# A graph network on one core: the edge-count matrix built from products of one-hot matrices, tile by tile

## The chip, the cores and the metric

One core of a Trainium2 chip runs the whole program; its inputs lie in HBM. The metric is the device time of one execution in microseconds. TensorE (PE) does matrix products, ScalarE (ACT), VectorE (DVE) and GpSimd (POOL) the elementwise work, and transfers between HBM and SBUF are issued by SP, ACT and POOL into queues that the core's 16 DMA engines serve. The granted clock (PEclk) is the share of TensorE's full speed that the chip allows.

## The reference

A graph has N = 6250 nodes with 128 features and 106250 edges, sorted by destination. Four graph layers follow each other; each combines the rows of a node's sources, then applies linear layers, norms and a residual:

```
agg = jax.ops.segment_sum(h[src], dst, num_segments=n)
...
summed = jax.ops.segment_sum(msg, row, num_segments=n)
...
msg_sum = jax.ops.segment_sum(x[src], dst, num_segments=n)
...
neigh = jax.ops.segment_max(msg, dst, num_segments=N)
...
neigh2 = jax.ops.segment_sum(msg2, dst, num_segments=N) / jnp.maximum(deg, 1.0)[:, None]
```

The first of these lines is computed three times, the second and third once each (the second with the edges turned round). These five sums are one product each with the same 6250 x 6250 matrix that holds, for each pair of nodes, how many edges run between them. The kernel builds this matrix, `counts`, once, as bf16 in HBM, together with its transpose `turned`.

## The kernel before

**Tiling.** Destinations are cut into NBLK = 10 chunks of BLK = 625 columns, sources into 50 tiles of TN = 125 rows, which lie on the partitions. A panel is one chunk of destinations by SUBJ = 5 source tiles, NSUB = 10 panels to a chunk, 100 panels to the matrix. In HBM a chunk of `counts` is laid out for 128 partitions with 640 columns for each source tile, so that a panel load takes 128 rows of 3200 bf16 values.

**Build (first stage).** ACT fills the ten chunks of `counts` with zeros (`zero_piece`). DVE (`dve_build`, 104 groups of 8 x 128 edges) compares each edge's key with the keys of its neighbours, which SP loads as shifted rows (`keys_in`), and so finds how often an edge occurs and where its count goes; POOL (`pool_build`, L825) writes the counts into HBM by 832 scatters of single elements. ACT loads the panels that are complete (`load_panel`, L417), and PE (`pe_first_dense`) multiplies each with three bf16 parts of x (L516) and transposes it (L522). ACT copies the transposed tiles out of PSUM (L730) and stores them to `turned` (L735). On the same queue as the keys, SP writes zeros to `shares`, a second matrix of the last layer (`blank_part`, 70 transfers of 128 rows). Between, DVE prepares the columns of shares (`dve_share_columns`, L949).

**Four passes.** The other four products with the matrix (`pe_dense`, L594) read it again from HBM: `sp_cast_panels` loads 100 panels a pass, from `counts` in passes 1, 2 and 4 and from `turned` in pass 3, into NPAN = 4 buffers of PAN. ACT and DVE (`act_casts`, `dve_casts`) turn each into 32-bit values in one of NCAST = 3 slots, and PE multiplies it with two parts of the features, in 20 matmuls. SP loads into a buffer when the cast four panels back is done:

```
                    sp.wait_ge(*cast_done(last))
                c, s = divmod(u, NSUB)
                if n == 3:
                    sp.dma_start(turned_panel[u % NPAN], turned[c:c + 1, :, s * TW:(s + 1) * TW].rearrange(
                        "a p f -> (a p) f")).then_inc(panel_in[u % NPAN], 16)
                else:
                    sp.dma_start(panel[u % NPAN].rearrange("p j d -> p (j d)"),
                                 piece(counts, c)[:, s * SUBJ * CJ:(s + 1) * SUBJ * CJ]
                                 ).then_inc(panel_in[u % NPAN], 16)
```

ACT also copies 15 blocks of zeros into `shares` around pass 1 (`blank_slices`), and POOL scatters the shares into it (L855), which begins near the end of the build.

**Last stage.** `sp_pool_rows` stores pooled rows to `table` (L1536, 125 partitions, 5 runs of 128 values each), POOL gathers them per edge (L405), PE reads panels of `shares`, and the result goes to `out` in the same form as to `table` (L1886).

Each engine runs its own program in order; semaphores tie them. There is no planner for what the change touches: the order is that of the loops. DMA names in the trace are destination<-source; buffers that share memory show under one name (a count tile lies in BB, the stages of turned tiles in PAN or X, one-hot rows in XP).

Of the kernel before, what the change touches and what calls it, by code (L numbers as in the profile page):

```python
# [5 lines left out]
N = 6250  # L6
E = 106250
# [22 lines left out]
NTURN = 4  # L30
KEYW = 8192.0
SPARE_GAP = 32
LAG_FIRST, LAG_FALL, LAG_LEAST = 18.0, 3.0, 2.0
KRW = GE + 256
NEAR = 255
KRS = GE - 128 + NEAR
# [4 lines left out]
ZBUILT = 7  # L41
ZEROS_AT = {"dense1": (1,) * 10, "taken1": 5, "dense2": (0,) * 10}
# [13 lines left out]
def build_program(nc, a, out):  # L56
# [3 lines left out]
    with ctx:  # L60
# [9 lines left out]
        key_rows = nc.dram_tensor("key_rows", [G, KRW], F32).ap()  # L70
        counts = nc.dram_tensor("counts", [NBLK + 1, CPIECE], BF16).ap()
# [5 lines left out]
        counts_flat = counts.rearrange("c (e o) -> (c e) o", o=1)  # L77
# [4 lines left out]
        def sb_with(name, shape, also, dt=F32R):  # L82
# [5 lines left out]
        X, CX = sb_with("X", ([128, N],), "CX")  # L88
        HH, XH = sb_with("HH", ([128, 6400],), "XH")
# [8 lines left out]
        panel = [PAN[:, :].bitcast(BF16)[:, u * SUBJ * CJ:(u + 1) * SUBJ * CJ].rearrange("p (j d) -> p j d", j=SUBJ)  # L98
                 for u in range(NPAN)]
        turned_panel = [w.rearrange("p j d -> p (j d)")[:, 0:TW] for w in panel]  # L100
        turned_tile = [w.rearrange("p (j d) -> p j d", j=SUBJ) for w in turned_panel]
        stage = [X[:, :].bitcast(BF16)[:, u * TW:(u + 1) * TW].rearrange("p (t k n) -> p t k n", t=TPB, n=TN)
                 for u in range(NTURN)]
        XP2F, CP = sb_with("XP2", ([128, 3200],), "CP")
        XP2 = XP2F[:, :].bitcast(BF16)
        xpart = [HH[:, 0:3200].bitcast(BF16).rearrange("p (j f) -> p j f", f=D),
                 HH[:, 3200:6400].bitcast(BF16).rearrange("p (j f) -> p j f", f=D),
                 XP2.rearrange("p (j f) -> p j f", f=D)]
# [17 lines left out]
        zneed_i = sb("zneed_i", [1, G], I32)  # L126
# [13 lines left out]
        val_slot = [sb(f"val_slot{b}", [128, GT], BF16) for b in range(2)]  # L140
# [6 lines left out]
        pneed_i, limits = plan_row[:, 0:G].bitcast(I32), plan_row[:, G:G + NBLK]  # L147
# [3 lines left out]
        gneed_f, gneed_i = plan_more[:, 0:NBLK], plan_more[:, NBLK:2 * NBLK].bitcast(I32)  # L151
# [42 lines left out]
        row_h = DEG[0:G, 848:848 + KRW].bitcast(I32)
        src_h = DEG[0:G, 2128:2128 + KRW].bitcast(I32)
        row_i = row_h[:, 128:128 + GE]
        prev_i = row_h[:, 127:127 + GE]
        key_row = DEG[0:G, 3408:3408 + KRW]
        row_pen = DEG[0:G, 4688:4688 + GE]

        in_sums = DEG[0:TN, 5728:5728 + NBLK * NBLK * TPB].rearrange("p (c j) -> p c j", c=NBLK)
# [5 lines left out]
        KR = [BB[:, b * KRW:b * KRW + KRS] for b in range(2)]  # L207
# [8 lines left out]
        lo_gap = BB[:, 2560:2560 + T]  # L216
        lo_spare = BB[:, 2560 + T:2560 + 2 * T]
        hi_gap = BB[:, 2560 + 2 * T:2560 + 3 * T]
        key_e = BB[:, 2560 + 3 * T:2560 + 4 * T]
        equal_to = BB[:, 2560 + 4 * T:2560 + 4 * T + 384].bitcast(BF16)  # L220
        left = [AA[:, b * 640:(b + 1) * 640].rearrange("p (j f) -> p j f", f=D) for b in range(2)]
# [10 lines left out]
        turn_ps = [PS[:, 2048 + 512 * m:2048 + 512 * m + 320].bitcast(BF16).rearrange("p (k n) -> p k n", n=128)  # L232
# [17 lines left out]
        setup_done = sem("setup_done")  # L250
# [4 lines left out]
        general_used = sem("general_used")  # L255
        pen_out = sem("pen_out")
        source_zero = sem("source_zero")
        zero_out = [sem(f"zero_out{b}") for b in range(2)]
        zeroed = sem("zeroed")
        plan_ready = sem("plan_ready")  # L260
        key_done = sem("key_done")
        key_out = sem("key_out")
        kr_in = [sem(f"kr_in{b}") for b in range(2)]
        kr_used = sem("kr_used")
        slot_chain = sem("slot_chain")
        place_chain = sem("place_chain")
        slot_ready = sem("slot_ready")
# [227 lines left out]
        def pe_first_dense(pe):  # L495
# [34 lines left out]
            for b in range(2):  # L530
                chunk(0, b)
# [2224 lines left out]
```

## Time and profile before

| | |
|---|---|
| median of 3 runs | 4142.99 us (4138.83 to 4152.0) |
| the profiled execution | 4123.12 us, its span 4121.1 us |
| build | 0 to about 1299 us |
| pass 1, 2, 3, 4 | 1305 to 1686, 1732 to 2073, 2104 to 2433, 2479 to 2818 us |
| last stage | 2818 to 4121 us |
| mean granted clock of TensorE | 0.912 |

The span runs from the first to the last instruction; 2.0 us of the profiled execution lie outside it. The stages are cut where the first and last matmul of L594 in each pass stand.

### The profile page before, as it was taken

The numbers are of one execution on the slowest core, as the hardware profiler recorded it, in microseconds if no ns is written. First come the engines' busy times: TensorE is split into PE (matmuls) and PEld (weight loads), VectorE is DVE, ScalarE is ACT, GpSimd is POOL, SyncE is SP. The second block draws the span as 40 slices with busy tenths as digits, with TensorE's granted clock in tenths as the row PEclk, the third lists the DMA queues.
The fourth block names the chain that finished last, engine by engine and source line by source line (L and its number), as shares of the span: only waits on it lengthen the run. The fifth ranks groups of instructions, "written<-read, shape, count | busy, mean of one in ns | idle before, by whom it ended". The sixth has DMA issues, their size and how long they took to land.

```text
span 4121.1 us, 62989 instructions
## 1 busy us (share of the span) xinstructions
PE 3097.7 (75%) x20849; PEld 2706.6 (66%) x20849; DVE 2216.3 (54%) x5844; ACT 1752.3 (43%) x3473; POOL 2479.9 (60%) x2510
## 2 busy tenths in 40 slices
PE   0004887555457799689979999997479989899998
PEld 0003665444346798589969988996467777777776
DVE  6866666666663543478862235454334444444446
ACT  0002555333236455467775545555233333333321
POOL 3677777776744444355555666552677777777740
PEclk9999998777778899899989989998679999999999
DMA  9999999899864899967748855872447777777765
GB/s 370 381 367 363 360 366 347 312 356 364 322 243 156 264 342 324 332 235 270 264 123 292 266 187 187 267 257 87 130 139 242 257 242 263 261 245 261 246 236 176
DMA packets 299609, 1102.74 MB, mean 268 GB/s; under 512 B 95681, under 2 KB 108256, under 8 KB 284113
## 3 DMA queue, kind: packets, MB, share of 16 engines
q1 hardware_dynamic: 154694, 740.02, 50.7%
q10 hardware_dynamic: 64778, 303.80, 19.8%
q0 software_dynamic: 79872, 55.32, 5.7%
q8 instruction: 175, 2.87, 0.3%
q14 instruction: 90, 0.73, 0.1%
HBM read 810.91 MB, written 337.16 MB: 279 GB/s over the span
## 4 chain that ended last, share of the span: by engine, by line
PE 38%; POOL 22%; DMA 19%; issue 10%; DVE 4%; ACT 4%; ACTq 1%; POOLq 1%; DVEq 0%; SPq 0%
PE PS L594 23%; POOL PAN L405 19%; DMA counts<-SSB 9%; PE PS L516 5%; DMA PAN<-counts 4%; DMA BB<-key_rows 4%; POOL counts L825 3%; PE PS L1606 2%; PE PS L522 2%; DMA counts<-val_slot,idx_slot 2%; PE PS L572 1%; DVE CX L470 1%; ACT CX L460 1%; PE PS L1240 1%; ACT ST L1348 1%
## 5 line engine op out<-in xcount | busy, mean ns | idle before, releaser
L855 POOL DMA_INDIRECT shares<-dst_f,spare x832 | 844.3, 1015 | 776.5 <-DMA shares<-dst_f,spare 543.6
L825 POOL DMA_INDIRECT counts<-val_slot,idx_slot x832 | 811.9, 976 | 375.4 <-issue 279.2
L405 POOL DMA_INDIRECT PAN<-table,src_i x832 | 811.0, 975 | 342.9 <-issue 269.7
L516 PE MATMUL PS<-PAN,HH 125*128 125x375 bf16 x2000 | 362.8, 305 | 638.7 <-DMA PAN<-counts 638.7
L516 PEld LDWEIGHTS PS<-PAN,HH 125*128 125x128 bf16 x2000 | 180.0, 101 | 680.4 <-issue 510.1
L730 ACT ACTIVATE X<-PS 125x625 bf16<-125x625 bf16 x500 | 345.1, 692 | 491.1 <-PE PS L522 484.8
L594 PE MATMUL PS<-CX,XH 125*128 125x376 f32 x2000 | 470.1, 317 | 69.3 <-ACT CX L460 42.7
L594 PE MATMUL PS<-CX,XL 125*128 125x376 f32 x2000 | 463.2, 314 | 0.0
L1692 ACT ACTIVATE BB<-PAN,ew 128x128 f32<-128x128 f32 x832 | 254.2, 388 | 442.5 <-DMA PAN<-table,src_i 442.5
L470 DVE CAST CX<-PAN 125x3125 fp32r<-125x3125 bf16 x80 | 230.9, 2886 | 274.5 <-PE PS L594 235.8
L594 PEld LDWEIGHTS PS<-CX,XH 125*128 125x128 f32 x2000 | 317.2, 197 | 73.4 <-issue 39.7
L594 PE MATMUL PS<-CP,XH 125*128 125x376 f32 (+1 forms) x1330 | 306.3, 312 | 14.7 <-ACT CP L460 7.9
L594 PEld LDWEIGHTS PS<-CX,XL 125*128 125x128 f32 x2000 | 316.8, 196 | 0.0
L1024 DVE SCALAR_TENSOR_TENSOR ST<-BB,spare 128x255 bf16<-128x255 f32 x624 | 262.0, 483 | 82.5 <-DMA BB<-key_rows 72.5
L460 ACT ACTIVATE CX<-PAN 125x3125 fp32r<-125x3125 bf16 x80 | 224.4, 2812 | 186.6 <-PE PS L594 107.1
L594 PE MATMUL PS<-CP,XL 125*128 125x376 f32 (+1 forms) x1330 | 302.3, 309 | 0.0
L1606 PE MATMUL PS<-PAN,HH 125*128 125x375 f32 (+1 forms) x1000 | 292.4, 442 | 1.5 <-issue 1.5
L1606 PE MATMUL PS<-XP,HH 125*128 125x375 f32 (+1 forms) x1000 | 282.9, 430 | 13.8 <-DVE HH L1798 13.1
L949 DVE SCALAR_TENSOR_TENSOR DEG<-DEG 128x127 bf16 (+1 forms) x832 | 267.8, 354 | 8.9
L1785 DVE TENSOR_TENSOR DEG<-DEG,PS 128x375 f32<-128x375 f32 (+1 forms) x180 | 85.7, 480 | 320.1 <-PE PS L1606 320.1
L1758 DVE TENSOR_TENSOR_SCAN BB<-BB,PS 128x1024 f32<-128x1024 f32 x104 | 243.4, 2341 | 15.8 <-PE PS L1574 15.3
L470 DVE CAST CP<-PAN 125x3125 fp32r<-125x3125 bf16 x53 | 158.6, 2992 | 170.8 <-PE PS L594 146.7
(317 smaller groups left out, 6048.7 us busy)
## 6 DMA issues: line engine op xcount, KB each, us to landing
PAN<-counts SPq DMA_DIRECT2D x300, 800.0 KB
shares<-SSB SPq DMA_DIRECT2D x70, 1600.0 KB
counts<-SSB ACTq DMA_DIRECT2D x10, 8000.0 KB, 35.0
PAN<-counts ACTq DMA_DIRECT2D x100, 800.0 KB
XP<-shares SPq DMA_DIRECT2D x50, 1600.0 KB
PAN<-shares SPq DMA_DIRECT2D x50, 1600.0 KB
turned<-X ACTq DMA_DIRECT2D x100, 781.2 KB
PAN<-turned SPq DMA_DIRECT2D x100, 781.2 KB
```

What stands on the lines that cost most here:

```text
L405: nc.gpsimd.indirect_dma_start(out=gbuf[g % 2][:, k, :], out_offset=None, in_=source, in_offset=bass.IndirectOffsetOnAxis(ap=src_i[:, t:t ...
L460: last = nc.scalar.activation(cast_tile(v), cast_source(v), ACT.Copy)
L470: nc.vector.tensor_copy(cast_tile(v), cast_source(v)).then_inc(cast_dve, 1)
L516: nc.tensor.matmul(dense_ps[b][h], xpart[part][0:TN, s * SUBJ + j, :], panel[u % NPAN][0:TN, j, lo:lo + w], start=(s == 0 and j == 0 and p ...
L594: last = nc.tensor.matmul(wide_ps[b][h][:, 0:w], halves[part][0:TN, s * SUBJ + j, :], cast_tile(v)[:, j, lo:lo + w], start=(s == 0 and j = ...
L730: nc.scalar.activation(stage[u % NTURN][0:TN, t, :, :], turn_ps[m][0:TN, :, 0:TN], ACT.Copy, accum_out=in_sums[:, s, bass.ds(i * (2 * TPB) ...
L825: nc.gpsimd.indirect_dma_start(out=counts_flat, out_offset=bass.IndirectOffsetOnAxis(ap=idx_slot[b][:, k:k + 1], axis=0), in_=val_slot[b][ ...
L855: nc.gpsimd.indirect_dma_start(out=shares_flat, out_offset=bass.IndirectOffsetOnAxis(ap=share_at[:, t:t + 1], axis=0), in_=share[:, t:t + ...
L949: last = nc.vector.scalar_tensor_tensor(out=share_junk[:, k * 128:k * 128 + 2 * HALO + 1], in0=half_key[:, bass.ds(lo, 2 * HALO + 1)], sca ...
L1024: last = nc.vector.scalar_tensor_tensor(out=junk[k], in0=KR[b][:, k * 128:k * 128 + NEAR], scalar=key_e[:, at(k, 1)], in1=mask[:, :], op0= ...
L1606: last = nc.tensor.matmul(part_ps[h], h_rows[0:TN, c * SUBJ + j, :], wpanel[u % NWP][0:TN, j, lo:lo + w], start=(j == 0), stop=(j == SUBJ ...
L1692: last = nc.scalar.activation(weighed[:, k, :], gbuf[g % 2][:, k, :], ACT.Copy, scale=ew[:, g * GT + k:g * GT + k + 1])
```

## The change

A tile is now 125 destinations by all 6250 sources. Edges are sorted by destination, so the edges of ND = 5 neighbouring destinations lie in a window of WIN = 128 edges; 25 windows make a tile. POOL fetches the windows (20 gathers, all before the tiles start), and keys of each edge (its destination within the window with the source tile, and the source within its tile) are turned to lie on the partitions. For each window DVE writes two one-hot matrices, 128 edges by 125 and by 5 x 50 = 250, in bf16; PE multiplies them (L526), which gives the counts of 5 destinations; ACT copies four such products at a time from PSUM into the count tile. PE then multiplies the count tile with the three parts of x and a column of ones in one matmul per source tile (L543), and transposes it (L545); ACT copies the transposed parts into a stage. SP stores the count tile to `counts` and the stage to `turned`, with the zeros of `shares` between. The zeros of `counts`, the keys, the scatters and the panel loads of the build are gone. `counts` is laid out by tiles, and the passes load panels from this layout, 125 partitions of 5 x 625 values; the casts put them into the order that `pe_dense` reads.

```diff
+ND = 5
+NTILE = N // TN
+BPT = TN // ND
+BPC = BLK // ND
...
+HOTW = 256
+HOT_SIZES = (4, 4, 4, 4, 4, 4, 1)
...
-        counts = nc.dram_tensor("counts", [NBLK + 1, CPIECE], BF16).ap()
+        counts = nc.dram_tensor("counts", [NTILE, 128, N], BF16).ap()
...
+        panel = [PAN[:, :].bitcast(BF16)[:, u * SUBJ * CJ:u * SUBJ * CJ + TW] for u in range(NPAN)]
...
+        count_tile = [w.rearrange("p (j d) -> p j d", d=TN) for w in
+                      (BB[0:TN, 0:TW].bitcast(BF16), BB[0:TN, 3200:3200 + TW].bitcast(BF16))]
+        stage = [w.rearrange("p (s f) -> p s f", s=NBLK) for w in
+                 (PAN[0:TN, 0:TW].bitcast(BF16), PAN[0:TN, 3200:3200 + TW].bitcast(BF16))]
...
-        def load_panel(eng, n, of, i, b, s):
-
-            u = b * NSUB + s
-            eng.wait_ge(panel_used, i * (2 * NSUB) + (NBLK * NSUB * n + u + 1))
-            eng.dma_start(panel[u % NPAN].rearrange("p j d -> p (j d)"),
-                          piece(of, i * 2 + b)[:, s * SUBJ * CJ:(s + 1) * SUBJ * CJ]).then_inc(panel_in[u % NPAN], 16)
...
-                    sp.dma_start(turned_panel[u % NPAN], turned[c:c + 1, :, s * TW:(s + 1) * TW].rearrange(
-                        "a p f -> (a p) f")).then_inc(panel_in[u % NPAN], 16)
+                    sp.dma_start(panel[u % NPAN][0:TN, :], turned[c, 0:TN, s * TW:(s + 1) * TW]
+                                 ).then_inc(panel_in[u % NPAN], 16)
                 else:
-                    sp.dma_start(panel[u % NPAN].rearrange("p j d -> p (j d)"),
-                                 piece(counts, c)[:, s * SUBJ * CJ:(s + 1) * SUBJ * CJ]
+                    sp.dma_start(panel[u % NPAN][0:TN, :].rearrange("p (t f) -> p t f", t=TPB),
+                                 counts[c * TPB:(c + 1) * TPB, 0:TN, s * BLK:(s + 1) * BLK].rearrange("t p f -> p t f")
...
+            def bundle(t, m):
+
+                g = t * NHOT + m
+                ring, to = hot_slot(t, m)
+                pe.wait_ge(hot_ready, g + 1)
+                if g > 1:
+                    pe.wait_ge(hot_kept, g - 1)
+                for k in range(HOT_SIZES[m]):
+                    last = nc.tensor.matmul(to[:, k, 0:ND * NTILE], hot[:, ring, k, 0:TN],
+                                            hot[:, ring, k, 128:128 + ND * NTILE], start=True, stop=True)
+                last.then_inc(hot_full, 1)
...
+                for k in range(SUBJ):
+                    j = s * SUBJ + k
+                    nc.tensor.matmul(agg_wide, count_tile[t % 2][:, j, :], x_wide[0:TN, j, :], start=(j == 0),
+                                     stop=False)
+                    last = nc.tensor.transpose(turn_ps[n % 2][0:TN, k, 0:TN], count_tile[t % 2][:, j, :],
+                                               ident_h[0:TN, 0:TN])
+                last.then_inc(turns_full, 1)
...
-        def zero_piece(act, c):
-
-            zeros = SSB[:, 0:1000].bitcast(BF16).unsqueeze(1).to_broadcast([128, CROW // 2000, 2000])
-            act.dma_start(counts[c:c + 1, 0:128 * CROW].rearrange("a (p r f) -> (a p) r f", p=128, f=2000),
-                          zeros).then_inc(zero_out[c % 2], 16)
...
+            def keep_bundle(t, m):
+
+                g = t * NHOT + m
+                act.wait_ge(hot_full, g + 1)
+                if m == 0 and t > 1:
+                    act.wait_ge(agg_made, t - 1)
+                    act.wait_ge(tile_out[t % 2], 16 * (t // 2))
+                n, first = HOT_SIZES[m], 4 * m
+                nc.scalar.activation(
+                    count_tile[t % 2].rearrange("p j (k d) -> p k j d", d=ND)[:, first:first + n, :, :],
+                    hot_slot(t, m)[1][:, 0:n, 0:ND * NTILE].rearrange("p k (j d) -> p k j d", d=ND), ACT.Copy
+                ).then_inc(hot_kept, 1)
...
+            def keep_turns(t, s):
+
+                n = t * NSUB + s
+                act.wait_ge(turns_full, n + 1)
+                if s == 0 and t > 1:
+                    act.wait_ge(turned_out[t % 2], 16 * (t // 2))
+                nc.scalar.activation(stage[t % 2][:, s, :].rearrange("p (k n) -> p k n", k=SUBJ),
+                                     turn_ps[n % 2][0:TN, :, 0:TN], ACT.Copy).then_inc(turns_kept, 1)
...
-            def keys_in(i, b):
-                sp.wait_ge(kr_used, i * 2 + (b + 1))
-                row = key_rows[bass.ds(i * 2 + b, 1), 1:1 + KRS]
-                sp.dma_start(KR[b], bass.AP(row.tensor, row.offset, [[1, 128], [1, KRS]])).then_inc(kr_in[b], 16)
...
+            def store_tile(t):
+                sp.wait_ge(hot_kept, NHOT * (t + 1))
+                sp.dma_start(counts[t, 0:TN, :], count_tile[t % 2].rearrange("p j d -> p (j d)")
+                             ).then_inc(tile_out[t % 2], 16)
+
+            def store_turned(t):
+                sp.wait_ge(turns_kept, NSUB * (t + 1))
+                sp.dma_start(turned[:, 0:TN, t * BLK:(t + 1) * BLK].rearrange("s p f -> p s f"), stage[t % 2]
+                             ).then_inc(turned_out[t % 2], 16)
...
+            blanks = 0
+            for t in range(NTILE + 1):
+                if t < NTILE:
+                    store_tile(t)
+                if t:
+                    store_turned(t - 1)
+                while blanks < min(10 * ZBUILT, (t + 1) * 10 * ZBUILT // NTILE):
+                    blank_part(*divmod(blanks, 10))
+                    blanks += 1
...
-                for k in range(GT):
-                    nc.gpsimd.indirect_dma_start(
-                        out=counts_flat, out_offset=bass.IndirectOffsetOnAxis(ap=idx_slot[b][:, k:k + 1], axis=0),
-                        in_=val_slot[b][:, k:k + 1], in_offset=None).then_inc(counted[b], 16)
...
+            def window(k, c):
+                nc.gpsimd.indirect_dma_start(
+                    out=win_to[k][:, c, :], out_offset=None, in_=pairs,
+                    in_offset=bass.IndirectOffsetOnAxis(ap=first_i[0:BPC, k, c:c + 1], axis=0)).then_inc(win_rest[k] if c else win_first[k], 16)
...
-                for k in range(GT):
-                    last = nc.vector.scalar_tensor_tensor(
-                        out=junk[k], in0=KR[b][:, k * 128:k * 128 + NEAR], scalar=key_e[:, at(k, 1)], in1=mask[:, :],
-                        op0=ALU.is_equal, op1=ALU.mult, accum_out=acc[b][:, k:k + 1])
...
+                for k in range(HOT_SIZES[m]):
+                    nc.vector.tensor_scalar(hot[:, ring, k, 0:TN], iota_h[:, 0:TN], p_cols(c)[:, at + k:at + k + 1], None,
+                                            ALU.is_equal)
+                    last = nc.vector.tensor_scalar(hot[:, ring, k, 128:128 + ND * NTILE], iota_h[:, 0:ND * NTILE],
+                                                   q_cols(c)[:, at + k:at + k + 1], None, ALU.is_equal)
+                last.then_inc(hot_ready, 1)
...
+                nc.vector.tensor_reduce(out=agg_rows[t % 2], in_=agg_ps3.rearrange("p (q f) -> p f q", q=3), axis=AX.X,
+                                        op=ALU.add).then_inc(agg_kept, 1)
```

SP's program in the build, before: `key_rows` are the keys, `SSB` holds zeros, `in_..._half` are edges for the shares.

```order
L771 DMA BB<-key_rows 128x1151 x2
L782 DMA shares<-SSB 128x4x800
L792 DMA DEG<-in_dst_half 128x1084
L792 DMA DEG<-in_src_half 128x1084
L792 DMA DEG<-in_ew_half 128x1084
L771 DMA BB<-key_rows 128x1151 x2
```

In the change, the same place: the first tiles' stores.

```order
L826 DMA DEG<-in_ew_half 128x1084
L816 DMA counts<-BB 125x6250
L811 DMA shares<-SSB 128x4x800
L816 DMA counts<-BB 125x6250
L821 DMA turned<-PAN 125x10x625
L811 DMA shares<-SSB 128x4x800
```

The key loads are gone; for each tile there is a store of the count tile and one of the stage, both with 125 partitions, and one or two of the 70 zero transfers, in one queue.

SP's program from the end of the build over the passes to the last stage, before:

```order
L771 DMA BB<-key_rows 128x1151 x2
L491 DMA PAN<-counts 128x3200 x200
L488 DMA PAN<-turned 128x3125 x100
L491 DMA PAN<-counts 128x3200 x100
L1536 DMA table<-DEG 125x5x128 x10
L1875 DMA BB<-start_penalty 128x1024 x2
```

And in the change:

```order
L821 DMA turned<-PAN 125x10x625
L811 DMA shares<-SSB 128x4x800 x2
L821 DMA turned<-PAN 125x10x625
L500 DMA PAN<-counts 125x5x625 x200
L497 DMA PAN<-turned 125x3125 x100
L500 DMA PAN<-counts 125x5x625 x100
L1574 DMA table<-DEG 125x5x128 x10
L1913 DMA BB<-start_penalty 128x1024 x2
```

The number and the order of the panel loads is kept; each now has 125 partitions, and those of `counts` five pieces of 625 values for each. The stores to `table` behind them are as before.

## Rows read from the trace of the kernel before

**Rows 1.** Page: span, busy time by engine, DMA share in 40 slices.

```profile
span 4121.1 us, 62989 instructions
PE 3097.7 (75%) x20849; PEld 2706.6 (66%) x20849; DVE 2216.3 (54%) x5844; ACT 1752.3 (43%) x3473; POOL 2479.9 (60%) x2510
DMA  9999999899864899967748855872447777777765
```

**Rows 2.** Windows: us, busy us of PE, PEld, DVE, ACT, POOL, granted clock, DMA share, GB/s.

```profile
0.00:110.00 110.00, 2.07 (x10) 1.32 (x10) 72.93 (x198) 0.00 (x0) 44.52 (x46) 1.00 0.98 371
110.00:1299.00 1189.00, 610.21 (x5730) 475.31 (x5730) 750.96 (x3962) 418.27 (x1055) 799.27 (x821) 0.86 0.91 334
1305.00:1686.00 381.00, 332.01 (x2175) 324.58 (x2175) 171.40 (x89) 189.14 (x103) 177.95 (x181) 0.93 0.87 297
1732.00:2073.00 341.00, 324.64 (x2173) 318.98 (x2172) 281.81 (x118) 236.11 (x633) 177.18 (x184) 0.97 0.73 261
2104.00:2433.00 329.00, 313.42 (x2081) 305.27 (x2080) 114.20 (x212) 206.01 (x204) 205.15 (x176) 0.98 0.76 247
2479.00:2818.00 339.00, 331.36 (x2212) 319.14 (x2211) 167.79 (x170) 193.58 (x124) 194.71 (x202) 0.99 0.72 236
2818.00:4121.00 1303.00, 1100.36 (x6187) 902.09 (x6185) 594.96 (x943) 442.24 (x1227) 813.87 (x835) 0.91 0.63 215
```

**Rows 3.** Chain of waits: total us, times, longest us.

```profile
PE PS L516 <- DMA PAN<-counts: 638.7, 12, 341.0
```

**Rows 4.** Chain that ended last, inside pass 3: start us, us, what.

```profile
2173.24 28.93 PE PS L594 x200
```

**Rows 5.** Windows of four stretches, columns as in rows 2.

```profile
24.00:28.00 4.00, 0.24 (x4) 0.14 (x4) 3.79 (x6) 0.00 (x0) 0.00 (x0) 1.00 1.02 411
100.00:200.00 100.00, 0.00 (x0) 0.00 (x0) 84.54 (x315) 0.00 (x0) 63.42 (x65) 1.00 1.01 380
2887.00:2890.00 3.00, 0.58 (x3) 0.39 (x3) 1.24 (x3) 0.28 (x1) 0.00 (x0) 0.68 0.36 107
4096.00:4106.00 10.00, 5.85 (x34) 5.69 (x33) 8.10 (x29) 1.70 (x6) 0.00 (x0) 0.69 0.36 110
```

**Rows 6.** Timeline of SP's queue at the end.

```profile
4088.14 26.70 SPq L1886 DMA_DIRECT2D out<-BB  x7
```

**Rows 7.** DMA queue 0, then groups of transfers on queues SPq and ACTq.

```profile
q0 software_dynamic: 79872, 55.32, 5.7%
PAN<-counts SPq DMA_DIRECT2D x300, 800.0 KB
shares<-SSB SPq DMA_DIRECT2D x70, 1600.0 KB
PAN<-turned SPq DMA_DIRECT2D x100, 781.2 KB
shares<-blank ACTq DMA_DIRECT2D x15, 3200.0 KB, 15.1
table<-DEG SPq DMA_DIRECT2D x10, 312.5 KB
out<-BB SPq DMA_DIRECT2D x10, 312.5 KB
```

**Rows 8.** Lines (busy us, mean ns), then timelines of POOL and DVE (start us, us).

```profile
L730 ACT ACTIVATE X<-PS 125x625 bf16<-125x625 bf16 x500 | 345.1, 692 | 491.1 <-PE PS L522 484.8 <-issue 4.1 <-ACT X L730 0.5
L949 DVE SCALAR_TENSOR_TENSOR DEG<-DEG 128x127 bf16 (+1 forms) x832 | 267.8, 354 | 8.9
L1700 ACT ACTIVATE BB<-PS 128x1024 f32<-128x1024 f32 x104 | 105.9, 1018 | 252.6 <-PE PS L1582 248.2 <-issue 4.4
L1038 DVE TENSOR_SCALAR hi_i<-hi_f 128x8 int32<-128x8 f32 x104 | 18.9, 182 | 0.0
...
56.60 1.28 POOL L825 DMA_INDIRECT counts<-val_slot,idx_slot  x1 [43.08 <-DVE idx_slot L1046]
...
1202.11 0.59 DVE L871 TENSOR_SCALAR BB<-DEG 128x832 int32<-128x832 int32 x1 [12.23 <-DMA counts<-val_slot,idx_slot]
```

More of the change, by code:

```diff
@@ L215, in build_program @@
                   for w in (XP2F[:, :], PAN[:, 3200:6400])]
[L216 to L221, printed above, removed]
+        lo_spare, lo_gap, hi_gap = (tail[:, k * T:(k + 1) * T] for k in range(3))
         PS = ctx.enter_context(nc.psum_tensor("PS", [128, 4096], F32))
@@ L538, in add_own, with hot_slot @@
-        def add_own(to, tile):
-            for t in range(TPB):
-                h, lo = (0, t * TN) if t < 3 else (1, t * TN - HALF)
-                for part in range(3):
-                    last = nc.tensor.matmul(to[h][:, lo:lo + TN],
-                                            xpart[part][0:TN, tile(t), :].rearrange("p a f -> p (a f)"),
-                                            ident_h[0:TN, 0:TN], start=False, stop=(part == 2 and t in (2, 4)))
-            return last
+        def hot_slot(t, m):
+            return (t * NHOT + m) % HOT_RING, hot_ps[(t * NHOT + m) % 2]
@@ L959, in dve_share_places @@
             lo_at, hi_at = wide(lo_gap), wide(hi_gap)
-            temps = [wide(BB[:, j * T:(j + 1) * T]) for j in range(3)]
+            temps = [wide(XP2F[:, j * T:(j + 1) * T]) for j in range(3)]
             spare_at = wide(lo_spare)
@@ new lines, in dve_build @@
+            nc.vector.memset(x_wide[0:TN, :, 3 * D:3 * D + 1], 1.0)
+            dve.wait_ge(first_row, 1)
+            for c in range(NBLK):
+                placed_after(dve, nc.vector.scalar_tensor_tensor(
+                    out=spare[0:BPC, :], in0=first_ps, scalar=thr[:, c:c + 1], in1=ones[0:BPC, 0:1].to_broadcast([BPC, T]),
+                    op0=ALU.is_lt, op1=ALU.mult, accum_out=first_f[0:BPC, 2, c:c + 1]))
+            placed_after(dve, nc.vector.tensor_scalar(first_f[0:BPC, 3, :], first_f[0:BPC, 2, :], 1.0, 0.0, ALU.subtract,
+                                                      ALU.max))
@@ new lines, in dve_build @@
+            placed_after(dve, nc.vector.tensor_copy(iota_h[:, :], iota_f[:, :]))
+            dve.wait_ge(first_at, 1)
+            chosen(0, 1)
+            dve.wait_ge(x_in, 16)
+            for s in range(3):
+                split_x(s)
+            first_temps = [PAN[0:BPC, 5120 + WIN * k:5120 + WIN * (k + 1)].unsqueeze(1) for k in range(2)]
+            keys(0, 1, first_temps)
+            chosen(1, NBLK)
+            for s in range(3, 6):
+                split_x(s)
+            dve.wait_ge(keys_kept, 1)
@@ L2616, in _ @@
             nc.tensor.transpose(PS[0:G, 128:256], most, ident[:, :]).then_inc(lohi_ps, 1)
+            for lo, hi in ((0, 512), (512, T)):
+                last = nc.tensor.matmul(first_ps[:, lo:hi], ones[0:1, 0:BPC], dst_f[0:1, lo:hi], start=True, stop=True)
+            last.then_inc(first_row, 1)
             pe.wait_ge(lohi_done, 2)
@@ L2626, in _ @@
             load_flag(pe)
-            either(pe, lambda: pe_first_dense(pe), lambda: pe_general(pe, 0))
+            either(pe, lambda: pe_build(pe), lambda: pe_general(pe, 0))
             def usual_rest():
```

627 lines of the change are left out of this document (288 added, 339 removed).

## Prediction

> **What bounds the kernel now.** I read the page's first parts, then one table of windows by stage, then the chain and the waits inside the stages, and last the DMA groups. The span is 4121.1 us; TensorE (PE) is busy 75% of it and no other engine over 60%, while the DMA row stands at 9 in the first twelve slices but two [rows 1]. The stages read differently [rows 2]. In the build (110 to 1299) PE works 610 us of 1189 and the DMA engines are 0.91 busy: the zeros of `counts` and `shares`, the scatters, the panels and the turned tiles fill them, and PE waits 638.7 us for counts panels, 341.0 of them at once at the start [rows 3]. In the four passes PE is busy 313 to 332 us of 329 to 381, at granted clocks of 0.93 to 0.99, with DMA shares of 0.72 to 0.87; the chain inside a pass is PE alone, 28.93 us for ten panels of 200 matmuls [rows 4]. So a panel has 2.89 us to come in before PE waits for it. The last stage, 1303 us, has nothing of the counts matrix in it. The build therefore is the only stage the change aims at; but the change also rewrites the form of all 400 panel loads, which today are hidden.
>
> **What the order shows.** Every store of the build and every panel load of the passes leaves SP with 125 partitions where it had 128. The rows have a price for that. Transfers with 128 partitions and runs of 3200 bytes or more move 411 GB/s at a share of 1.02 (24 to 28 us), and 380 GB/s at 1.01 in a stretch that also holds zeros and scatters (100 to 200 us). Stores with 125 partitions, `out<-BB` and `table<-DEG`, 125x5x128 in runs of 512 bytes, move 110 GB/s (4096 to 4106) and 107 GB/s (2887 to 2890), both at a share of 0.36 [rows 5]. Two thirds of the engines idle, so short runs alone are not what limits them (that would keep all engines busy). It is not a wait for one transfer after the other either: the rate holds for ten microseconds, 1.1 MB, while SP issues seven `out<-BB` of 312.5 KB from 4088.14 on [rows 6], so more than one lay in the queue. Stores as such are not slow: the zeros are stores too.
>
> The Trainium skill, "DMA: Bandwidth & Descriptors", section "Why a DMA increments its semaphore by 16 and not by 1", gives a rule: a transfer uses the largest number of engines up to 16 that divides the slowest dimension of both sides, the lowest-numbered ones, loads and stores alike; 125 gives 5. The share of 0.36 agrees roughly (5 of 16 is 0.31); no run here shows a load of 125 partitions. By this rule alone, 5/16 of 411 is 128 GB/s for everything, and the sum below would be 1632 + 6 + 2441 + 129 + 40 + 1303 + 2 = about 5550 us.
>
> **Price of a 125-partition transfer.** Low end: 107 GB/s, the lower row, though with shorter runs than the new ones. High end: 0.36 of the engines at the rate a unit of share gives in the 128-partition row, 411/1.02 x 0.36 = 145 GB/s. For runs of 6250 and 12500 bytes I take the middle, 126; for runs of 1250 bytes, nearer to the 512 of the row, a third of the way, 120. Loads are priced as the stores, since the share goes with the partitions and not with the direction in the rows there are.
>
> **Build, per tile of 125 destinations (50 tiles).** Removed: zeroing `counts`, key rows, 832 scatters, 100 panel loads, turned stores with 128 partitions. Added on the DMA queue: `counts<-BB` 125x6250, 1,562,500 bytes at 126: 12.4 us; `turned<-PAN` 125x10x625, 1,562,500 bytes in 1250-byte runs at 120: 13.0 us; and the zeros of `shares` that stay, 70 of 1600 KB over 50 tiles [rows 7], 1.4 x 1.638 MB at 380 GB/s: 6.0 us, on all engines and so also on the few that carry the stores. Sum 31.4 us.
>
> The engines have less. PE: the old build ran 100 panels of 12,500 columns in 610 us, 0.49 ns a column [rows 2]; a tile is 25x250 + 50x385 + 50x125 + some 600 = 32,400 columns, 15.8 us at the granted clock of 0.86 there, 27 if the clock falls to its lower level (1.2 GHz, 0.50), so below 31.4 either way. ACT: six copies of 1000 PSUM columns at 1018 ns and ten of 625 at 692, 13 us, about 14 with the small ones. DVE: 25 pairs of one-hot compares, 125 and 250 columns. The nearest rows are tensor_scalar with 8 columns, 182 ns, and 832 columns, 590 ns: along that line 240 + 302 ns, 13.5 us for 25; only the slope gives 4.6 us. With some 18 share columns a tile at 354 ns, 6.4 us, and one reduction under 0.6 us: 11 to 20 us [rows 8]. All of this lies under the stores, since SP's queue holds two tiles (two count tiles, two stages); were the stores free, DVE, PE and ACT would set a pace of 16 to 20 us.
>
> Start: today the first scatter issues at 56.6 us [rows 8]; the new chain adds ten compares over 832 columns (6 us or more), two dependent rounds of gathered windows, transposes, and the split of x. I take about twice that, 110 us (bounds 60 and 150). Build: 110 + 50 x 31.4 = 1680 us, against 1305 before. So what the 639 us wait gave back is taken by the stores.
>
> **Passes.** 300 panels `PAN<-counts` 125x5x625, 781,250 bytes at 120: 6.51 us each, 1953 us; 100 `PAN<-turned` 125x3125 at 126: 6.20 us, 620 us. PE needs 2.89 a panel, casts about as much (under 3 us on alternating engines): both are hidden now, even at half the clock (5.8 us). SP waits for a cast four panels back, so four loads are in flight; the same few engines carry all four, which is why more in flight does not help. To this the 15 `shares<-blank` of 3200 KB [rows 7], 3.28 MB at 380: 8.6 us each, 129 us. The share scatters now fall into the passes: queue q0's 5.7% of the span is 235 us for three groups of 832; a third is 78, at least nothing; I take 40. The gaps between passes today (46, 31 and 46 us, between the stretches of [rows 2]) cost nothing more, because the loads of the next pass run ahead in four panel buffers and three casts, some 46 us of loading. First panel after the build: 6 us, as from 1299 to 1305.
>
> **Sum.** 1680 + 6 + 1953 + 620 + 129 + 40 + 1303 (last stage, unchanged) + 2 outside the span (4123.1 to 4121.1) = 5733, forecast **5730 us**. The profiled execution, 4123.1, lies 20 us (0.5%) under the median of the runs, 4143, and a result may lie as far from the sum. Bounds: all at 107 GB/s, 150 start, 78 for scatters: build 150 + 50 x 35.2 = 1910, passes 400 x 7.30 = 2920, with 6, 129 and 1305 together 6350. All at 145, 60 start, no scatters: 60 + 50 x 27.6 = 1440, 400 x 5.39 = 2155, together 5035.
>
> **Rivals.**
> A, the other side: **the new transfers spread over nearly all engines**, and the 0.36 belongs to those particular stores. Then the build goes at the engines' pace, 110 + 50 x 18 + one tile or two of tail (60) = 1070, the passes stay 1513 (1305 to 2818), and the whole is 1070 + 6 + 1513 + 1303 + 2 = 3894 us. It decides at a panel in about 4.3 us, 180 GB/s: there the 1742 us left for 400 panels bring the time back to 4123. For it: the new stores are large and contiguous. Against: two different 125-partition stores at the same 0.36 and 107 to 110 GB/s, and none faster. Chance 0.06.
> B, **only stores are narrow**, loads take all engines: build 1680, passes as before, 1680 + 6 + 1513 + 1303 + 2 = 4504 us. For it: no load of 125 partitions in the rows. Against: the narrowness goes with partitions in all rows. Chance 0.06.
> C, **short runs are the cause**, not partitions: 12,500-byte and 6250-byte runs would go at 400 and the 1250-byte ones at 107: per tile 3.9 + 14.6 + 6.0 = 24.5, build 1335; 300 x 7.30 = 2190 and about 330 + 31 for the turned pass; with 6, 129, 40 and 1305 about 5370 us. Against it the share. Chance 0.04.
>
> **Numbers.** The forecast 0.84, A 0.06, B 0.06, C 0.04. A tells faster, with 0.01 left over for anything landing within 0.3% (the runs of before lie from 4138.8 to 4152.0, so less than 0.3% can't be told from no change); all else is slower: faster 0.06, same 0.01, slower 0.93. The range leaves out A, B and the outer ends of the bounds, which need both prices at their ends together: 5250 to 6200; C lies in it.
>
> **What the new profile would show.** The first turned panels and counts panels: windows inside a pass with a DMA share near 0.36 and 107 to 130 GB/s, PE busy about 45%, PE and the casts waiting for `PAN<-counts` and `PAN<-turned`, passes of 600 to 750 us, the turned one shortest. In the build: PE waiting for ACT, ACT for `counts<-BB` and `turned<-PAN` to land, 31 us between tiles, some share above 0.36 for the zeros. The last stage at 1303 us. I would be wrong if passes stay near 340 us (A or B), if the build's tiles come every 16 to 20 us with DVE the engine without idle time (A), or if the turned pass alone keeps its 329 us (C).

## The result and the profile after

The change takes 6017.41 us (median of 10 runs, 5951.38 to 6103.92) against 4141.24 us (10 runs, 4123.35 to 4152.0): ratio 1.4429, interval [1.4392, 1.4466]. The forecast was 5730 us in a range of 5250 to 6200: slower, as forecast, and inside the range, 5% above the point. The executions of the change fall into two groups, and the ratio is that of the faster one, whose median is 5975.44 us. The profiled execution of the change is one of its longer ones (6096.84 us, span 6095.1), so sizes below are also read from a second profiled execution of the same code, `e_same`, with 5970.64 us.

Windows by stage of the change, columns as in rows 2: build, pass 1, the gap after it, passes 2, 3 and 4, last stage.

```profile
110.00:1836.00 1726.00, 866.05 (x6494) 737.76 (x6494) 774.34 (x4319) 747.32 (x989) 17.13 (x18) 0.75 0.44 159
1836.00:2624.00 788.00, 461.54 (x2180) 433.26 (x2180) 174.39 (x91) 192.07 (x106) 387.23 (x400) 0.73 0.43 142
2624.00:2688.00 64.00, 19.25 (x58) 10.97 (x58) 18.05 (x36) 22.20 (x36) 0.00 (x0) 0.62 0.84 282
2688.00:3444.00 756.00, 473.12 (x2174) 446.44 (x2174) 286.12 (x121) 239.15 (x634) 344.58 (x360) 0.75 0.34 107
3476.00:4072.00 596.00, 409.95 (x2087) 381.82 (x2086) 114.32 (x219) 207.12 (x205) 44.64 (x41) 0.83 0.33 130
4116.00:4780.00 664.00, 447.09 (x2226) 411.40 (x2224) 168.56 (x172) 193.95 (x125) 0.00 (x0) 0.82 0.33 115
4780.00:6095.00 1315.00, 1102.81 (x6171) 903.16 (x6171) 593.56 (x941) 441.99 (x1227) 819.12 (x832) 0.91 0.63 213
```

Against [rows 2] every stage that moves the counts matrix is longer, and in each the DMA share has fallen, from 0.91 to 0.44 in the build and from 0.72 to 0.33 in pass 4. A longer stage with idle transfer engines is the sign to see. The last stage, 1315 against 1303, has kept its share. The clock was granted at 0.73 to 0.83 in the passes, 0.93 to 0.99 before: PE now stops between panels.

The same view of four stretches inside the stages: between two groups of zeros in the build, during one, in pass 4 and in pass 3.

```profile
880.00:904.00 24.00, 14.00 (x116) 11.97 (x114) 14.30 (x84) 11.40 (x15) 0.00 (x0) 0.86 0.32 113
906.00:910.00 4.00, 0.00 (x0) 0.00 (x0) 0.00 (x0) 0.00 (x0) 0.00 (x0) 0.50 1.01 388
4200.00:4700.00 500.00, 325.43 (x1539) 300.25 (x1540) 113.70 (x60) 131.74 (x53) 0.00 (x0) 0.80 0.33 117
3600.00:4000.00 400.00, 275.68 (x1389) 257.52 (x1389) 55.53 (x42) 117.19 (x48) 0.00 (x0) 0.82 0.32 133
```

Stores and loads with 125 partitions all stand at 0.32 to 0.33, as the stores of [rows 5] stood at 0.36; the zeros, with 128, at 1.01 and 388 GB/s in the same queue. Runs of 1250 bytes move 117 GB/s (pass 4), runs of 6250 bytes 133 (pass 3).

The chain of waits of the change (total us, times, longest us), the rows that answer to [rows 3]:

```profile
PE PS L543 <- ACT PAN L763: 773.2, 46, 20.2
DVE CX L479 <- DMA PAN<-counts: 665.5, 49, 27.6
ACT PAN L763 <- DMA turned<-PAN: 624.4, 46, 21.2
ACT BB L752 <- DMA counts<-BB: 187.6, 42, 7.9
```

In the build PE waits for ACT's copies, and ACT for the two stores; 50 tiles come every 34 us (32.8 in `e_same`). In the passes the casts wait for panels. And SP's queue in the build (start us, us of issue):

```profile
876.75 28.75 SPq L811 DMA_DIRECT2D shares<-SSB  x1
905.54 2.39 SPq L816 DMA_DIRECT2D counts<-BB  x1
907.98 2.38 SPq L821 DMA_DIRECT2D turned<-PAN  x1
910.39 29.73 SPq L811 DMA_DIRECT2D shares<-SSB  x2
```

SP sits 28 to 30 us on the issue of one or two transfers of zeros, each of which itself moves in some 4 us. The first two windows of the group above show what happens meanwhile: a share of 0.32 while SP sits (880 to 904 us) and 1.01 right after (906 to 910). So the zeros do not fill the idle engines; narrow and wide take turns. What holds the issue back is not in the rows.

### The profile page after: what moved, and what is told of

It is laid out like the page before. It is cut to its first block, busy times and chain, and to the rows that moved or that the text cites. A ratio compares the mean times of both kernels' runs of the same rounds, so it can differ in the third digit from the quotient of the medians.

```text
span 6095.1 us, 59001 instructions
## 1 busy us (share of the span) xinstructions
PE 3845.5 (63%) x21633; PEld 3371.7 (55%) x21633; DVE 2249.2 (37%) x6179; ACT 2092.2 (34%) x3413; POOL 1653.8 (27%) x1695
## 3 DMA queue, kind: packets, MB, share of 16 engines
q0 software_dynamic: 55808, 57.64, 3.7%
## 4 chain that ended last, share of the span: by engine, by line
DMA 36%; SPq 30%; POOL 13%; issue 6%; ACT 5%; PE 4%; DVE 4%; ACTq 1%; another core or an unknown queue 0%; POOLq 0%; DVEq 0%
DMA PAN<-counts 21%; SPq L811 18%; POOL PAN L416 13%; SPq L500 10%; DMA PAN<-turned 8%; DMA turned<-PAN 6%; SPq L816 2%; PE PS L1644 1%; ACT CX L469 1%; SPq L821 1%; ACT CP L469 1%; ACT CX L466 1%; ACTq L705 1%; ACT CB L469 1%; ACT ST L1386 1%
## 5 line engine op out<-in xcount | busy, mean ns | idle before, releaser
L543 PE MATMUL PS<-XR,BB 125*125 125x385 bf16 x2500 | 683.5, 364 | 791.8 <-ACT PAN L763 773.2
L543 PEld LDWEIGHTS PS<-XR,BB 125*125 125x125 bf16 x2500 | 377.2, 151 | 893.5 <-ACT PAN L763 784.6
L763 ACT ACTIVATE PAN<-PS 125x625 bf16<-125x625 bf16 x500 | 347.2, 695 | 710.3 <-DMA turned<-PAN 624.4
L545 PE MATMUL PS<-ident_h,BB 125*125 125x125 bf16 x2500 | 582.2, 233 | 0.0
L752 ACT ACTIVATE BB<-PS 125x1000 bf16<-125x1000 f32 (+1 forms) x350 | 424.4, 1213 | 259.3 <-DMA counts<-BB 187.6
L636 PEld LDWEIGHTS PS<-CP,XH 125*128 125x128 f32 x1330 | 270.2, 250 | 343.8 <-issue 336.5
L545 PEld LDWEIGHTS PS<-ident_h,BB 125*125 125x125 bf16 x2500 | 384.0, 154 | 0.0
L1037 DVE TENSOR_SCALAR XP<-iota_h,ew 128x125 bf16<-128x125 bf16 x750 | 190.2, 254 | 451.4 <-PE PS L526 451.1
L1039 DVE TENSOR_SCALAR XP<-iota_h,ST 128x250 bf16<-128x250 bf16 x1250 | 351.9, 281 | 0.0
L469 ACT ACTIVATE CP<-PAN 125x3125 fp32r<-125x3125 bf16 x60 | 168.9, 2815 | 470.5 <-DMA PAN<-counts 286.1
```

The costliest lines, as they stand in the source:

```text
L469: last = nc.scalar.activation(cast_to(v), cast_source(v), ACT.Copy)
L543: nc.tensor.matmul(agg_wide, count_tile[t % 2][:, j, :], x_wide[0:TN, j, :], start=(j == 0), stop=False)
L545: last = nc.tensor.transpose(turn_ps[n % 2][0:TN, k, 0:TN], count_tile[t % 2][:, j, :], ident_h[0:TN, 0:TN])
L636: last = nc.tensor.matmul(wide_ps[b][h][:, 0:w], halves[part][0:TN, s * SUBJ + j, :], cast_tile(v)[:, j, lo:lo + w], start=(s == 0 and j = ...
L752: nc.scalar.activation(count_tile[t % 2].rearrange("p j (k d) -> p k j d", d=ND)[:, first:first + n, :, :], hot_slot(t, m)[1][:, 0:n, 0:ND ...
L763: nc.scalar.activation(stage[t % 2][:, s, :].rearrange("p (k n) -> p k n", k=SUBJ), turn_ps[n % 2][0:TN, :, 0:TN], ACT.Copy).then_inc(turn ...
```

## The experiments

**Theory:** the number of engines that a transfer uses is the largest number up to 16 that divides its partition count; 125 then leaves five. This is the rule of the Trainium skill, "DMA: Bandwidth & Descriptors", section "Why a DMA increments its semaphore by 16 and not by 1", which speaks of the slowest dimension of both sides, here the partitions; the experiments ask whether it holds here for stores and loads. **Rivals:** short runs or the new layout make the transfers slow, or anything under 128 partitions does; one queue is the limit; other work on the engines.

**Only the loads with 128 partitions**, three rows of zeros written once to `counts` and `turned`.

```diff
-                    sp.dma_start(panel[u % NPAN][0:TN, :], turned[c, 0:TN, s * TW:(s + 1) * TW]
+                    sp.dma_start(panel[u % NPAN], turned[c, :, s * TW:(s + 1) * TW]
...
-                                 counts[c * TPB:(c + 1) * TPB, 0:TN, s * BLK:(s + 1) * BLK].rearrange("t p f -> p t f")
+                                 counts[c * TPB:(c + 1) * TPB, :, s * BLK:(s + 1) * BLK].rearrange("t p f -> p t f")
```

> The change with one difference: the 400 panel loads of the passes take 128 partitions instead of 125 (three rows of zeros are written beside the data once, about 10 us). Stores stay at 125. Theory (a transfer uses only as many of the 16 engines as divide its partition count, 5 for 125): loads move about 380 GB/s, a panel comes in about 2.2 us, PE is the bound again, passes of about 340 to 390 us as in the kernel before, build unchanged near 1840 us; whole 4650 to 4800 us. Rival (short runs of 1250 bytes, or the five pieces of each row, make the loads slow): passes stay at 660 to 780 us, whole about 6000 us.

Measured: 4619.12 us (4 runs), ratio to before 1.119 [1.1153, 1.1227]. Windows of its build and passes 1 to 4:

```profile
110.00:1792.00 1682.00, 866.38 (x6502) 737.01 (x6502) 789.10 (x4354) 751.90 (x992) 15.65 (x17) 0.76 0.44 164
1792.00:2184.00 392.00, 335.98 (x2183) 327.37 (x2183) 174.56 (x91) 190.71 (x104) 195.19 (x198) 0.93 0.89 285
2224.00:2568.00 344.00, 323.99 (x2176) 317.73 (x2176) 283.03 (x121) 238.37 (x636) 187.73 (x195) 0.97 0.78 258
2596.00:2932.00 336.00, 319.67 (x2092) 309.19 (x2093) 120.04 (x224) 210.17 (x210) 212.76 (x183) 0.97 0.70 242
2972.00:3316.00 344.00, 336.43 (x2232) 322.79 (x2231) 169.84 (x174) 194.18 (x125) 177.11 (x185) 0.99 0.72 227
```

More bytes (three rows more), the same runs of 1250 bytes in five pieces, and the passes are those of [rows 2] again, PE-bound. The rival of runs and layout falls; rival B too, since 1.36 ms (against `e_same`, below) hang on loads alone. The whole came out 31 us under the 4650 expected, mostly because the build took 1682 us here, as it did in `e_same`.

**Only the stores of the build with 128 partitions**, after three rows of zeros are written once to the buffers that they leave from.

```diff
-                sp.dma_start(counts[t, 0:TN, :], count_tile[t % 2].rearrange("p j d -> p (j d)")
+                sp.dma_start(counts[t, :, :], count_wide[t % 2]
...
-                sp.dma_start(turned[:, 0:TN, t * BLK:(t + 1) * BLK].rearrange("s p f -> p s f"), stage[t % 2]
+                sp.dma_start(turned[:, :, t * BLK:(t + 1) * BLK].rearrange("s p f -> p s f"), stage_wide[t % 2]
```

> The change with one difference: the 100 stores of the build take 128 partitions instead of 125; the loads stay at 125. Theory: the stores of a tile need about 8 us instead of 28, the build is then set by DVE at about 21 us for a tile, 50 x 21 + 120 = 1170 us instead of 1838; passes unchanged at about 2940 us; whole 5300 to 5450 us. Rival (the stores in the build only hide an engine that needs nearly as long, ACT with its waits or PE at the low clock, 27 us): build 1450 to 1500 us, whole about 5650 us.

Measured: 5138.46 us (4 runs, 5076.41 to 5180.78). Windows of its build and pass 4:

```profile
110.00:948.00 838.00, 756.50 (x6494) 663.01 (x6494) 764.56 (x4322) 727.87 (x989) 18.14 (x19) 0.96 0.89 333
3148.00:3812.00 664.00, 449.68 (x2226) 414.03 (x2226) 169.10 (x174) 193.87 (x124) 0.00 (x0) 0.81 0.33 115
```

The build ends near 948 us; I had expected 1170 with DVE as the bound. A tile takes 838/50 = 16.8 us on average, start and end included; PE, DVE and ACT are all 87 to 91% busy, the DMA engines at a share of 0.89, and the clock is granted at 0.96. The rival (another engine hidden right under the stores) falls further.

**Both**, the two edits together.

> Stores of the build and loads of the passes with 128 partitions, nothing else changed. Theory: both gains together, build about 1170, passes about 1540, last stage 1305 us, whole about 4030 us, 2 to 3% faster than the kernel before. Rival (the one-hot build is no faster than the scatters even with free stores): build 1300 us or more, whole 4150 us or more.

Measured: 3778.76 us (4 runs, 3768.24 to 3785.91), ratio 0.9159 [0.9123, 0.9196]: this version beats both kernels, and by more than the 4030 us expected, since the build again ends at 948. Windows of its build, passes 1 and 4 and last stage:

```profile
110.00:948.00 838.00, 756.88 (x6494) 663.21 (x6494) 764.29 (x4321) 728.03 (x989) 21.09 (x23) 0.96 0.89 334
948.00:1336.00 388.00, 331.85 (x2177) 323.55 (x2177) 172.21 (x90) 190.49 (x105) 191.04 (x193) 0.94 0.90 288
2120.00:2464.00 344.00, 335.77 (x2233) 322.31 (x2232) 169.89 (x174) 194.08 (x124) 178.24 (x186) 0.99 0.72 227
2464.00:3770.00 1306.00, 1094.65 (x6174) 897.28 (x6172) 593.98 (x941) 442.00 (x1227) 817.69 (x832) 0.92 0.62 215
```

The gain over the kernel before is the build, 948 against 1305 us. The parts add up within 50 us: from 5983.1 (`e_same`), loads alone save 1364, stores alone 845 (887 with the shorter two of its four executions), both 2204. The chain that ended last runs through PE in the middle of this build, with the products with x, the transposes and the one-hot products. There four tiles take 60.5 us, 15.1 for one, and nothing idles much any more:

```profile
200.00:900.00 700.00, 669.67 (x5931) 595.19 (x5929) 662.39 (x3974) 647.64 (x873) 0.00 (x0) 1.00 0.96 362
```

PE is 96% busy, DVE 95%, ACT 93%, and the DMA share is 0.96: even with wide stores the transfers are close to being a bound again.

**Other partition counts.** Each pass loads its panels in another cut; nothing else is changed but the three rows of zeros.

```diff
+        PARTS = {1: ((0, 126),), 2: ((0, 127),), 3: ((0, 112), (112, TN)), 4: ((0, 120), (120, TN))}
...
+                for lo, hi in PARTS[n]:
```

> The change with another number of partitions in each pass's loads: 126 in pass 1, 127 in pass 2, two transfers of 112 and 13 in pass 3, two of 120 and 5 in pass 4; the build unchanged. Theory (engines = largest number up to 16 that divides the partitions: 14, 1, 16 and 13, 15 and 5): pass 1 about 400 us, pass 2 about 34 us for a panel and 3400 us, passes 3 and 4 about 340 us each; whole about 7700 us. Rival (anything that is not the full 128 partitions is slow, about like 125): pass 1 and pass 2 660 to 780 us, whole about 5700 to 6000 us.

Measured: 7886.37 us (one execution). Windows of its four passes:

```profile
1792.00:2264.00 472.00, 349.89 (x2183) 336.00 (x2183) 175.34 (x91) 191.52 (x105) 189.63 (x193) 0.88 0.91 231
2388.00:5740.00 3352.00, 543.23 (x2146) 516.18 (x2146) 284.15 (x117) 238.76 (x633) 543.49 (x566) 0.55 0.08 25
5776.00:6132.00 356.00, 324.57 (x2090) 308.98 (x2089) 117.28 (x222) 208.85 (x208) 0.00 (x0) 0.97 0.87 223
6164.00:6584.00 420.00, 356.72 (x2240) 328.80 (x2239) 169.83 (x174) 194.42 (x125) 0.00 (x0) 0.98 0.87 181
```

|---|---|---|
| 125 | the change, 3600 to 4000 us | 5 (92% of the time) |
| 128 (zeros) | the change, 906 to 910 us | 16 (61%) |
| 127 | `e_rows`, 3500 to 5700 us | 1 (94%) |
| 112 and 13 | `e_rows`, pass 3 | 16 (48%) |
| 120 and 5 | `e_rows2`, pass 3 | 15 (52%) |
| 126 | `e_rows2`, pass 2, where loads pause in between | 14 (24%; 15 for 23%) |

These are the numbers that the theory gives. In the kernel before, the 125-partition stores to `out` of [rows 5] have five in flight too (51% of 4096 to 4106 us).

**A second set of cuts**, to see why 120 and 5 came out at 420.

```diff
+        PARTS = {1: ((0, 100), (100, TN)), 2: ((0, 126),), 3: ((0, 120), (120, TN)), 4: ((0, 112), (112, TN))}
```

> The change with other partitions in each pass's loads: 100 and 25 in pass 1, 126 in pass 2, 120 and 5 in pass 3 (runs of 6250 bytes), 112 and 13 in pass 4 (runs of 1250 bytes). Theory (engines 10 and 5, the five among the ten, so 15 rows of 6250 bytes on each of these; then 14; 15 and 5; 16 and 13): pass 1 about 4 us for a panel, with zeros and scatters 480 to 560 us, pass 2 350 to 400, pass 3 about 335 and pass 4 about 345 us. Rival (it was the runs of 1250 bytes in two transfers that made 120 and 5 partitions slow, 420 us): pass 3 about 335, pass 4 about 420 us. Second rival (it was the small transfer of 5 partitions): pass 3 about 400 us, pass 4 about 345 us.

Measured: 4926.16 us (one execution). Windows of its passes 3 and 4:

```profile
2812.00:3196.00 384.00, 331.31 (x2088) 310.64 (x2087) 115.72 (x222) 207.81 (x206) 179.39 (x151) 0.97 0.84 206
3232.00:3620.00 388.00, 347.46 (x2227) 323.06 (x2226) 169.05 (x174) 194.58 (x125) 161.47 (x168) 0.99 0.93 197
```

Pass 1 with 100 and 25 took 588 us, above the 480 to 560 expected; pass 2 with 126 took 360. In passes 3 and 4 both rivals are half right: 112 and 13 cost 356 us with long runs and 388 with short, 120 and 5 384 and 420; short runs add some 34 us (8 of them are what passes 3 and 4 differ by in `e_loads`), the cut with the small transfer some 30. Each time stands on one execution, and passes 3 and 4 hold 151 and 168 POOL instructions here, the scatters, where they hold none in `e_rows`. In `e_rows` pass 4 and here the share is 0.87 and 0.93 at 181 and 197 GB/s, where 128 partitions move 227 at 0.72: the busy engines move less each, and a packet of 1250 bytes takes 98 and 93 ns there (medians), 55 in pass 4 of `e_loads`. Why stays open.

**Turned tiles on ACT's queue.**

```diff
+            def store_turned(t):
+                act.wait_ge(turns_kept, NSUB * (t + 1))
+                act.dma_start(turned[:, 0:TN, t * BLK:(t + 1) * BLK].rearrange("s p f -> p s f"), stage[t % 2]
```

> The change with the stores of turned tiles issued by ACT on its own queue, count tiles and zeros still on SP; all still 125 partitions. Theory (both queues feed the same few engines): 32 to 34 us for a tile as before, build 1750 to 1840 us, whole within 100 us of the change. Rival (one queue is the limit, its transfers go one after the other): the two stores overlap, about 20 us for a tile, build about 1150 us, whole about 5300 us.

Measured: 6130.72 us, ratio 1.485 [1.4683, 1.5017]; the build is some 110 us longer than in `e_same`. Its window, and a line of its waits (total us, times, longest us):

```profile
110.00:1892.00 1782.00, 814.82 (x6494) 702.60 (x6494) 767.63 (x4318) 736.15 (x989) 19.98 (x21) 0.72 0.44 154
ACT BB L752 <- issue: 779.5, 24, 36.0
```

A second queue gives nothing, and the theory's "whole within 100 us" was missed too, on the slow side (147 us above `e_same`). The time alone does not refute the rival of one queue, since this version differs in one more thing: ACT, which also makes the copies, now sits on the issue of its stores, up to 36 us at a time. The packets do: in the build there are 162 us in which packets of both stores are in flight and none of the zeros, and over both queues together they are five for 86% of that time. So the two queues feed five engines between them and not ten; which ones is not in the rows.

**Small scatters**, to price the shares' scatters that now lie beside the narrow loads; this kernel writes only 2 of each 128 shares.

```diff
-                            in_=share[:, t:t + 1], in_offset=None).then_inc(shares_out[begun % 3], 16)
+                            in_=share[0:2, t:t + 1], in_offset=None).then_inc(shares_out[begun % 3], 16)
```

> The change with each of the 832 scatters of the shares cut from 128 elements to 2, so most of the shares matrix stays zero; all else the same, the number of scatters too. Theory (the scatters take time of the few engines that carry the panels): pass 2 falls from 701 to about 662 us, as pass 4 has it, pass 1 by as much, pass 3 a little; whole 80 to 120 us less. Rival (pass 1 and 2 are longer for the zeros and the sums of pass 2): no change in pass 2, whole within 30 us.

Measured: 6011.01 us (5975.91 and 6046.1), pass 2 716 us (676 in `e_same`, 756 in the first profile). It settles nothing: queue 0 moved 55808 packets in both kernels (57.27 MB here, 57.64 in `e_same`), so the packets I meant to take away were still there. The comparison shows only that pass 2 varies by 80 us between executions of the same code.

**The change once more.**

> The change itself once more, beside the others of this group. Both theories: about 5950 to 6100 us, build about 1840, passes about 780, 700, 680 and 660 us.

Measured: 5983.1 us (5970.64 and 5995.56), ratio 1.4492 [1.4408, 1.4576]. Windows of its build, pass 1, the gap and passes 2 to 4:

```profile
110.00:1780.00 1670.00, 859.65 (x6494) 732.70 (x6494) 772.84 (x4319) 746.22 (x989) 16.25 (x18) 0.76 0.44 164
1780.00:2584.00 804.00, 457.13 (x2176) 430.78 (x2176) 175.25 (x91) 190.87 (x105) 388.11 (x400) 0.75 0.42 138
2584.00:2652.00 68.00, 20.39 (x62) 11.77 (x62) 20.14 (x36) 23.27 (x38) 0.00 (x0) 0.64 0.81 277
2652.00:3328.00 676.00, 451.16 (x2176) 425.18 (x2176) 284.23 (x121) 239.38 (x635) 336.50 (x352) 0.79 0.35 120
3356.00:3952.00 596.00, 410.49 (x2086) 382.74 (x2084) 115.44 (x223) 207.99 (x207) 56.61 (x51) 0.83 0.33 131
3996.00:4660.00 664.00, 448.24 (x2228) 413.36 (x2228) 169.45 (x174) 193.85 (x124) 0.00 (x0) 0.81 0.33 115
```

## Why the prediction was right, step by step

**The mechanism** held for stores and loads: 125 partitions at a share of 0.32 to 0.33, the narrowness tied to the partition count and to nothing else that was varied (`e_loads`, `e_stores`, `e_rows`). The rule of the Trainium skill, "DMA: Bandwidth & Descriptors", section "Why a DMA increments its semaphore by 16 and not by 1", agrees with these traces: its 5 engines of 16 are 0.31, its single engine for 127 is 0.06 where the pass shows 0.08, 126 with 14 engines is wide, and the packets in flight are as many as its engines.

**Build:** 1680 forecast, 1780 (`e_same`) and 1836 measured. The price of a store was set too high in GB/s: 126 and 120 taken, 113 measured between the zeros, nearer to the low row. A tile took 32.8 to 34 us instead of 31.4, that is 70 to 130 us; some 30 more is the start (1780 - 50 x 32.8 = 140 instead of 110). The zeros were priced rightly, 388 GB/s against 380, and added in turn, as the sum had it.

**Passes:** the rates were near, 117 GB/s for 120 and 133 for 126. Pass 4 took 664 us for 651, pass 3 596 for 620, pass 2 676 for 651. Two terms failed, the gaps and the zeros in pass 1.

The gaps were to "cost nothing more", but they took 68, 28 and 44 us in `e_same` with only 43 us of that (five blocks of zeros) in the sum. Panels did run ahead, as forecast, but not far enough. The gap before pass 3, and a stretch right behind it:

```profile
3328.00:3356.00 28.00, 15.62 (x45) 9.28 (x46) 16.42 (x55) 21.26 (x57) 14.56 (x15) 0.76 0.35 116
3360.00:3375.00 15.00, 12.13 (x75) 10.56 (x74) 13.12 (x49) 13.47 (x46) 7.01 (x7) 0.99 0.38 7
```

Through the gap the loads go on at 116 GB/s; then the buffers are full, and they stand still (7 GB/s) until the new pass has freed some. In the next gap it is 99 GB/s, and then 2 GB/s for 22 us.

Pass 1 took 804 us for 651 + 86. Most of the other 67 us are the zeros, as a stretch of it with seven blocks of zeros shows beside one of pass 2 with as many scatters and no zeros:

```profile
2000.00:2550.00 550.00, 315.97 (x1448) 296.79 (x1449) 97.16 (x45) 124.72 (x62) 269.95 (x282) 0.74 0.41 139
2760.00:3260.00 500.00, 334.83 (x1588) 314.94 (x1588) 204.53 (x76) 173.28 (x471) 271.60 (x284) 0.78 0.34 116
```

Of the 76.5 MB of the first, seven blocks are 22.9 MB, which leaves 97 GB/s for the panels, where they have 117 without zeros: about 13 us lost to a block, not 8.6. By this estimate ten blocks and a hundred panels at 117 GB/s take about 800 us. Why a block costs more beside narrow loads is open.

The 40 us for scatters stood for nothing visible in this execution: 116 GB/s with 284 of them, and 117 in 4100 to 4600 us with none. The first profiled execution moved 106 GB/s in 2750 to 3350 us beside the same scatters, for a reason that no run shows.

In sum, by stages, from 5733: +100 build, +67, +25, -24 and +13 for the passes, +97 for the gaps, -40 for the scatters' term gives 5971; `e_same` took 5970.64. (The 6 us for a first panel fell away, and the last stage took 6 more.) That two terms which were too high, the scatters and pass 3, made up for 64 us of those that were too low was luck.

**Signs:** PE was to be busy about 45% of the passes and was busy 57 to 69% in `e_same`: at a granted clock of 0.75 to 0.83 its work of 313 to 332 us in a pass [rows 2] became 410 to 457. The reading of [rows 1] has a slip on which nothing rests: three of the first twelve slices of the DMA row stand below 9, not two.

**Covers:** casts, ACT and DVE stayed hidden. With wide stores DVE is busy 15.3 us for a tile, inside the 11 to 20 estimated; the engines' pace of 16 to 20 was slightly high, since a tile takes 15.1 us in the middle of that build and 16.8 on average, with PE on the chain.

**Rivals:** A's mechanism (all engines carry the new transfers) is false for 125 partitions; its time of 3894 us is near what padding to 128 gives, 3779, since that version brings A about. B is refuted by `e_loads`, whose gain lies in the loads alone, and C by the same 1250-byte runs, which move 227 GB/s there in pass 4 and keep PE supplied.

## What to carry to other kernels

Look at the DMA share together with GB/s before the bytes are counted: here a long stage with a share of a third had too few engines at work, not too many bytes. Then look at how many partitions a transfer has: 126 loaded a pass in 360 us, 127 in 3352, as the rule had it. A tile cut to fit the problem (125 rows) cost 70% of the transfer rate (117 to 133 GB/s where 128 partitions move 388 to 411); moving the unused rows along up to 128 was worth 2.2 ms here and turned a kernel 44% slower than its predecessor into one 8% faster. Where padding is impossible, two transfers with better partition counts help: 112 and 13 took 356 to 388 us for a pass, between the 336 to 344 of 128 (passes 3 and 4 of `e_loads`) and the 596 to 664 of 125.

## What was not expected

A wide transfer behind narrow ones in a queue did not use the idle engines: SP held its issue for 28 to 30 us. A block of zeros from ACT's queue beside narrow loads cost them about 13 us, where 8.6 were priced. Panels loaded in two cuts kept the engines 87 to 93% busy at 181 to 197 GB/s, less for each busy engine than one transfer of 128 partitions; no run here tells why.
